# Head scores over all 128 rows, and gate products of 80 columns, in a decoder layer on eight cores

## The edit

The keys are also loaded in a padded form, `kz`: for each head a plane of 128 rows by 512 tokens, in which the 32 rows of the head hold its keys and the other 96 hold zeros, which come from a table in DRAM. Ten loads, each into 32 partitions, write it after the last filter product has been read; the memory is that of the filters' spectra, and later the weighted scores `pmat` are written over it. A score product now contracts over 128 rows with all four heads' queries, a head at a time, and the filler products between the scores are gone. The gates' products have 80 columns of which 16 are used; the keys' share is summed directly in token order, with the biases added by one product, and the evacuation and the turning of the keys' share are gone. GpSimd copies the values into `cv` after the normalisation instead of beside it.

```diff
--- before.py
+++ after.py
@@ -56,6 +56,7 @@
 FF_BANKS = (0, 1, 3, 7)
 RESULTS = (slice(0, 2), slice(2, 3), slice(3, 4))
 FF_AHEAD = 4
+GW = 5 * 2 * NH
 
 
 def second_folds(j, cs):
@@ -136,7 +137,8 @@
     for h in range(NH):
         for c in range(2):
             pick[2 * DH * c + h, h, c], pick[2 * DH * c + DH + h, h, c] = 1.0, 1.0
-    return {"fwd": fwd, "inv": inv, "sums": sums, "diffs": diffs, "fsum": fsum, "moments": moments,
+    zeros = np.zeros((DH, KT, HT - 1, L), np.float32)
+    return {"zeros": zeros, "fwd": fwd, "inv": inv, "sums": sums, "diffs": diffs, "fsum": fsum, "moments": moments,
             "mask": mask, "causal": causal, "heads": heads, "pick": pick}
 
 
@@ -189,9 +191,8 @@
         win = sb("win", [P, KT, 3 * D])
         wout = sb("wout", [P, KT, D])
         wg = sb("wg", [P, 6, 2 * NH])
-        wkv = sb("wkv", [P, KT, 2 * NH])
-        gb = sb("gb", [2 * NH, 1])
-        kvt = sb("kvt", [2 * NH, L])
+        wkv = sb("wkv", [P, 6, 2 * NH])
+        gb = sb("gb", [1, 2 * NH])
         gain = sb("gain", [P, D])
         gain1 = sb("gain1", [P, D])
         b1c = sb("b1c", [P, FT])
@@ -255,6 +256,8 @@
         pb = ExitStack()
         qn = put(pb, "qn", [P, NT, D])
         q_t = put(pb, "q_t", [P, KT, L])
+        pmat = put(pb, "pmat", [P, NH, L])
+        kz = pmat
         th = put(pb, "th", [P, NT, 2 * NH])
         pre = put(pb, "pre", [P, NT, 2 * NH])
         fabs = put(pb, "fabs", [P, NT, NH])
@@ -275,7 +278,6 @@
         bd = put(pb, "bd", [P, KT, NT - 1, GV])
         inter = put(pb, "inter", [P, NT - 1, NH, V1])
         sc = put(pb, "sc", [P, NH, L])
-        pmat = put(pb, "pmat", [P, NH, L])
         num = put(pb, "num", [P, NT, NH, V1])
         sq = put(pb, "sq", [P, NT, NH, DH])
         ng = put(pb, "ng", [P, NT, NH, DH])
@@ -303,7 +305,7 @@
         s_awake, s_ident, s_sign = (sem(n) for n in ("s_awake", "s_ident", "s_sign"))
         s_ldb2, s_ldfs, s_fb0, s_fixed, s_biased = (sem(n) for n in ("s_ldb2", "s_ldfs", "s_fb0", "s_fixed", "s_biased"))
         s_wkv, s_gain, s_floor = sem("s_wkv"), sem("s_gain"), sem("s_floor")
-        s_kvp, s_kvt = sem("s_kvp"), sem("s_kvt")
+        s_kz = sem("s_kz")
         s_feat, s_silu, s_fold = sem("s_feat"), sem("s_silu"), sem("s_fold")
         s_midp, s_mid, s_fs, s_fsa, s_fsv, s_filt, s_filta = (sem(n) for n in (
             "s_midp", "s_mid", "s_fs", "s_fsa", "s_fsv", "s_filt", "s_filta"))
@@ -333,6 +335,10 @@
             "s_x3", "s_xp", "s_xh", "s_xl", "s_fp", "s_fr", "s_fl", "s_fo", "s_ob"))
 
         block = main.enter_context(nc.Block())
+
+        def gate_sums():
+
+            return bank[3][:, 0:NT * GW].rearrange("p (c n) -> p c n", c=NT)[:, :, 0:2 * NH]
 
         def wait_weighed(eng, n):
 
@@ -372,7 +378,7 @@
                          t_in["w2_t"].rearrange("(f p) n -> p f n", p=P)).then_inc(s_w2, 16)
             sp.dma_start(wout[:], t_in["w_out_t"].rearrange("(k p) n -> p k n", p=P)).then_inc(s_wout, 16)
             sp.dma_start(wg[:], t_in["gate_t"].rearrange("(k p) n -> p k n", p=P)).then_inc(s_gate, 16)
-            sp.dma_start(gb[:], t_in["gate_b"].unsqueeze(1), allow_slow_non_contiguous=True).then_inc(s_gate, 16)
+            sp.dma_start(gb[:], t_in["gate_b"].unsqueeze(0)).then_inc(s_gate, 16)
             sp.dma_start(k_t[:], t_in["ctx_t"].rearrange("(k p) t -> p k t", p=P)).then_inc(s_keys, 16)
             sp.dma_start(ctx[:], t_in["ctx"].rearrange("(t p) d -> p t d", p=P)).then_inc(s_ctx, 16)
             sp.dma_start(causal[:], c_in["causal"]).then_inc(s_causal, 16)
@@ -381,6 +387,15 @@
             sp.dma_start(b2c[:], t_in["b2"].partition_broadcast(P)).then_inc(s_late, 16)
             sp.dma_start(b1c[:], t_in["b1"].rearrange("(f p) -> p f", p=P),
                          allow_slow_non_contiguous=True).then_inc(s_late, 16)
+
+            sp.wait_ge(s_fu, 2 * FJ)
+            for r in range(HT):
+                own = kz[r * DH:(r + 1) * DH].rearrange("p (k j) t -> p k j t", k=KT)
+                sp.dma_start(own[:, :, r], t_in["ctx_t"].rearrange("(k r p) t -> r p k t", k=KT, r=HT)[r]).then_inc(s_kz, 16)
+                if r > 0:
+                    sp.dma_start(own[:, :, 0:r], c_in["zeros"][:, :, 0:r]).then_inc(s_kz, 16)
+                if r < HT - 1:
+                    sp.dma_start(own[:, :, r + 1:HT], c_in["zeros"][:, :, r:HT - 1]).then_inc(s_kz, 16)
 
             for i, tiles in enumerate(RESULTS):
                 sp.wait_ge(s_ob, i + 1)
@@ -430,7 +445,8 @@
             pool.dma_start(pick[:], c_in["pick"]).then_inc(s_cast, 16)
             pool.dma_start(mask[:], c_in["mask"]).then_inc(s_cast, 16)
             pool.wait_ge(s_gate, 32)
-            pool.tensor_tensor(wkv[:], wg[:, KT:2 * KT], wg[:, 2 * KT:3 * KT], ALU.add).then_inc(s_wkv, 1)
+            pool.memset(wkv[:, KT:6], 0.0)
+            pool.tensor_tensor(wkv[:, 0:KT], wg[:, KT:2 * KT], wg[:, 2 * KT:3 * KT], ALU.add).then_inc(s_wkv, 1)
 
             pool.wait_ge(s_unf, 1)
             pool.wait_ge(s_va, 2)
@@ -451,6 +467,7 @@
             inverse_root(3, 1, slice(1, 3))
             inverse_root(4, 1, slice(0, NT, 3))
             pool.wait_ge(s_ctx, 16)
+            pool.wait_ge(s_qn, NT)
             pool.tensor_copy(cv[:, :, :, 0:DH], ctx[:].rearrange("p t (h e) -> p t h e", h=NH))
             pool.wait_ge(s_late, 64)
             pool.tensor_scalar(gain1[:], gain[:], 1.0, None, ALU.add).then_inc(s_gain, 1)
@@ -599,15 +616,12 @@
             for i, t in enumerate(UNFOLDED):
                 act.wait_ge(s_gathered, i + 1)
                 act.activation(res2[:, t], bank[PROJECTED_BANKS[i]][:, 0:D], ACT.Copy).then_inc(s_res, 1)
-            act.wait_ge(s_gate, 32)
-            act.wait_ge(s_kvp, 1)
-            act.activation(kvt[:], bank[3][0:2 * NH, :], ACT.Identity, bias=gb[:, 0:1]).then_inc(s_kvt, 1)
 
             for i in range(2):
                 act.wait_ge(s_qtp, 2 * i + 1)
                 act.activation(q_t[:, 0, i * HALF:(i + 1) * HALF], bank[(6, 4)[i]][:, i * HALF:(i + 1) * HALF], ACT.Copy).then_inc(s_qt, 1)
             act.wait_ge(s_gp, 1)
-            act.activation(th[:], bank[3][:, 0:NT * 2 * NH].rearrange("p (c n) -> p c n", c=NT), ACT.Exp, scale=2.0 / CAP).then_inc(s_th, 1)
+            act.activation(th[:], gate_sums(), ACT.Exp, scale=2.0 / CAP).then_inc(s_th, 1)
 
             act.wait_ge(s_fabs, 1)
             act.activation(fexp[:], fabs[:], ACT.Exp, scale=-1.0).then_inc(s_fexp, 1)
@@ -869,24 +883,22 @@
             def gates(c):
 
                 for k in range(KT):
-                    last = pe.matmul(bank[3][:, c * 2 * NH:(c + 1) * 2 * NH], q_t[:, k, c * P:(c + 1) * P], wg[:, k],
-                                     start=False, stop=(k == KT - 1), skip_group_check=True)
+                    last = pe.matmul(bank[3][:, c * GW:(c + 1) * GW], q_t[:, k, c * P:(c + 1) * P],
+                                     wg[:, k:k + 5].rearrange("p a n -> p (a n)"), start=False, stop=(k == KT - 1),
+                                     skip_group_check=True)
                 return last
 
-            def keys_gates():
-
-                pe.wait_ge(s_wkv, 1)
-                pe.wait_ge(s_keys, 16)
+            def gate_biases():
+
+                pe.wait_ge(s_gate, 32)
+                pe.matmul(gate_sums(), ones[0:1], gb[:].unsqueeze(1).to_broadcast([1, NT, 2 * NH]), start=True, stop=False,
+                          skip_group_check=True)
+
+            def keys_gates(c):
+
                 for k in range(KT):
-                    last = pe.matmul(bank[3][0:2 * NH, :], wkv[:, k], k_t[:, k], start=(k == 0), stop=(k == KT - 1))
-                last.then_inc(s_kvp, 1)
-
-            def keys_gates_turned():
-
-                pe.wait_ge(s_kvt, 1)
-                for c in range(NT):
-                    pe.matmul(bank[3][:, c * 2 * NH:(c + 1) * 2 * NH], kvt[:, c * P:(c + 1) * P], ident[0:2 * NH, 0:2 * NH],
-                              start=(c == 0), stop=False, skip_group_check=True)
+                    pe.matmul(bank[3][:, c * GW:(c + 1) * GW], k_t[:, k, c * P:(c + 1) * P],
+                              wkv[:, k:k + 5].rearrange("p a n -> p (a n)"), start=False, stop=False, skip_group_check=True)
 
             forward(1, 0)
             forward(1, 1)
@@ -913,18 +925,21 @@
                     last = pe.matmul(bank[PROJECTED_BANKS[i]][:, 0:D], v2[:, k, t * P:(t + 1) * P], wout[:, k],
                                      start=False, stop=(k == KT - 1))
                 last.then_inc(s_op, 1)
-            keys_gates()
-            stay_awake(1, 7)
+            gate_biases()
+            pe.wait_ge(s_wkv, 1)
+            pe.wait_ge(s_keys, 16)
+            for c in range(NT - 1):
+                keys_gates(c)
 
             for i, t in enumerate(UNFOLDED):
                 if i == 2:
-                    keys_gates_turned()
+                    keys_gates(NT - 1)
                 pe.wait_ge(s_qn, i + 1)
                 for k in range(KT):
```

(30 more changed lines are left out.)

## The program it belongs to

```python
x = x + fft_conv_attention(layernorm(x))          # two orders, W_in, W_out
q, k, v = layernorm(x), ctx, ctx
pre = concat([q, k, v]) @ ifgate_w.T + ifgate_b   # 16 gates for each token
pre = 15 * tanh(pre / 15)
i_pre, f_pre = pre[:, :8], pre[:, 8:]
lf = cumsum(log_sigmoid(f_pre))                   # over tokens, for each head
log_d[t, s] = lf[t] - lf[s] + i_pre[s]            # s <= t, else -inf
m = max_s(log_d);  d_mat = exp(log_d - m)
scores = q_h @ k_h.T / sqrt(32)                   # for each head h
s_mat = scores * d_mat
h = s_mat @ v_h / (max(|sum_s s_mat|, exp(-m)) + 5e-5)
x = x + rmsnorm_per_head(h) * (1 + outnorm_w)
x = x + relu(layernorm(x) @ Q(W1).T + b1) @ Q(W2).T + b2
```

## Where the time went without the edit

| what | before |
|---|---|
| time, median of 3 runs | 125.75 us (124.77 to 126.28) |
| the profiled execution's own time, its slowest core's span | 125.73 us, 123.9 us |
| spans of the eight cores | 117.5 to 123.9 us |
| TensorE busy in products (core 4) | 114.3 us, 92% |
| VectorE, ScalarE, GpSimd busy | 85.0, 54.4, 33.1 us |
| share of TensorE in the chain that ended last | 72% |
| load of the keys, 512 KB, issue to landing | 5.7 us |

### Profiler output for the unedited kernel

The page is one execution under the profiler, slowest core; times in us unless marked ns, Lnnn a source line. Parts: engine busy times, 40 slices in busy tenths (PEclk is TensorE's granted clock), DMA queues, the critical chain, the costliest instruction groups (busy, mean ns, idle before and its releaser), DMA issues.

```text
span 123.9 us, 1861 instructions; the slowest of 8 cores (117.5 to 123.9 us)
## 1 busy us (share of the span) xinstructions
PE 114.3 (92%) x659; PEld 89.8 (72%) x663; DVE 85.0 (69%) x214; ACT 54.4 (44%) x112; POOL 33.1 (27%) x53
## 2 busy tenths in 40 slices
PE   6999999999999979989998899899999579899990
PEld 2544588688885669868377555789999569699980
DVE  4680497298639697989776893447299858973842
ACT  4020530501721695088422066057357048584960
POOL 4220026024256042241730024036040221206100
PEclk9999999999999999999999555589999855999999
DMA  3999999999840000000000000000000000000022
GB/s 89 158 307 310 217 227 293 287 242 261 249 37 0 0 0 5 0 0 0 0 3 0 5 0 3 0 0 0 0 8 0 0 0 0 0 5 0 0 85 85
DMA packets 7649, 8.90 MB, mean 72 GB/s; under 512 B 2516, under 2 KB 6358, under 8 KB 7640
## 3 DMA queue, kind: packets, MB, share of 16 engines
q1 hardware_dynamic: 7200, 8.71, 26.2%
q0 software_dynamic: 288, 0.07, 0.7%
q10 hardware_dynamic: 152, 0.01, 0.1%
HBM read 8.33 MB, written 0.52 MB: 71 GB/s over the span
## 4 chain that ended last, share of the span: by engine, by line
PE 72%; DVE 16%; ACT 5%; issue 4%; POOL 1%; DVEq 1%; ACTq 0%
PE bank L716 7%; PE bank L793 7%; PE bank L1101 6%; PE bank L771 6%; PE bank L947 5%; PE bank L825 4%; PE bank L809 4%; PE bank L757 3%; PE bank L734 3%; PE bank L913 3%; PE bank L836 3%; PE bank L1088 2%; PE bank L1024 2%; PE bank L722 2%; PE bank L872 2%
## 5 line engine op out<-in xcount | busy, mean ns | idle before, releaser
L716 PE MATMUL bank<-awake 128*128 128x512 bf16 x26 | 11.8, 579 | 1.6 <-DVE awake L1133 1.2
L418 POOL TENSOR_TENSOR spec<-prod 128x256 f32<-128x256 f32 x8 | 5.8, 730 | 17.6 <-DVE prod L1227 11.6
L1227 DVE TENSOR_TENSOR prod<-bank,filt 128x512 f32<-128x512 f32 x8 | 5.5, 689 | 6.1 <-ACT filt L528 3.1
L1460 DVE TENSOR_TENSOR ffl<-ff,ffh 128x256 fp32r<-128x256 f32 x16 | 7.0, 460 | 3.9 <-ACT ff L709 3.6
L706 ACT ACTIVATE ffh<-bank,b1c 128x256 fp32r<-128x256 f32 x16 | 7.8, 486 | 3.8 <-PE bank L1088 1.8
L410 POOL TENSOR_TENSOR rstd<-var,half 128x2 f32<-128x2 f32 x6 | 4.5, 758 | 17.9 <-DVE var L1146 17.9
L1477 DVE SCALAR_TENSOR_TENSOR pmat<-bank,sc 128x512 f32<-128x512 f32 x8 | 5.5, 690 | 4.5 <-ACT bank L641 2.8
L1088 PE MATMUL bank<-x3h,w1q 128*128 128x256 f32 x32 | 7.3, 327 | 0.6 <-ACT x3h L692 0.6
L947 PEld LDWEIGHTS bank<-q_t,k_t 32*128 32x128 f32 x64 | 6.3, 288 | 2.1 <-issue 1.3
L709 ACT ACTIVATE ff<-bank,b1c 128x256 f32<-128x256 f32 x16 | 7.8, 485 | 0.0
L1024 PE MATMUL bank<-cv,pmat 128*128 128x33 f32 x64 | 7.7, 271 | 0.0
(11 more groups left out here) (214 smaller groups left out, 276.7 us busy)
## 6 DMA issues: line engine op xcount, KB each, us to landing
w1n<-in_w_t_dram SPq DMA_DIRECT2D x1, 1024.0 KB, 18.8
w2n<-in_w_t_dram SPq DMA_DIRECT2D x1, 1024.0 KB, 21.4
win<-in_w_in_t_dram SPq DMA_DIRECT2D x1, 768.0 KB, 9.3
fwd<-table_fwd_dram SPq DMA_DIRECT2D x1, 768.0 KB, 14.3
inv<-table_inv_dram SPq DMA_DIRECT2D x1, 768.0 KB, 16.9
sums<-table_sums_dram SPq DMA_DIRECT2D x1, 514.0 KB, 7.4
res<-in_x_dram SPq DMA_DIRECT2D x2, 256.0 KB, 3.5
diffs<-table_diffs_dram SPq DMA_DIRECT2D x1, 512.0 KB, 8.1
```

The costliest lines, as they stand in the source:

```text
L418: pool.tensor_tensor(spec[:, g % 2, 0], m[:, 0], m[:, 1], ALU.subtract).then_inc(s_specc, 1)
L716: pe.matmul(bank[where][:], awake[:, 0:P], awake[:], start=True, stop=True)
L1227: dve.tensor_tensor(m[:, 0:2], both, filt[:, o, j:j + FJ + 1:FJ], ALU.mult).then_inc(s_m, 1)
L1460: dve.tensor_tensor(ffl[:, n % 4], ff[:, n % 4], ffh[:, n % 4].bitcast(F32), ALU.subtract).then_inc(s_fl, 1)
```

## Forecast, written ahead of the run

TensorE and its clock were taken to bound the kernel; decays starting 5.2 us sooner, then 43.6 to 44.7 us to the end, plus 1.8 us between span and time, gave 119.4 to 120.5 us; predicted 120.0 us, range 117.8 to 123.0 us.

## Timing with the edit

New time over old: 0.9586, so faster.

| | before | changed |
|---|---|---|
| time, median | 126.00 us (124.77 to 126.28, 4 runs) | 120.54 us (120.34 to 121.78, 4 runs) |
| ratio, 95% interval | | 0.9586 (0.9469 to 0.9703) |
| slowest core's span in the profiled execution | 123.9 us | 118.6 us |
| spans of the eight cores | 117.5 to 123.9 us | 115.7 to 118.6 us |
| filler products on the slowest core (`awake`), records and busy | 26, 11.8 us | 22, 7.9 us |

A forecast was written before the change was run, and what follows sets the result against it.

The forecast's parts named there:

- The time: Whole kernel: core 4 would end at 117.6 to 118.7 us; with 1.8 us between span and time, 119.4 to 120.5 us.
- What bounds the stage: Before the decay products: on slow cores about 4 us are TensorE's backlog at the lower level of its clock.
- The size of the step: Start of the decays: operands ready at about 74.0 us with TensorE there by then, 5.2 us off the start.
- the earlier gates: End of the gates, ahead of the scores: about 1.1 us sooner.
- The step that missed: Score products over all 128 rows: the denser array was expected to hold the clock at its upper level.
- The price of the padded scores: Score products over 128 rows: about 0.11 us a record, 0.9 us a head, some 4.5 us for heads 3 to 7.
- The load: New 2 MB load: can start at 50.5 us, has about 14 us, estimated at most 12 us with ten issues.
- The rival: Loads into 32 partitions land slower, at 72 us: scores 7 us late, about 127 us; slower by over 1% had chance 0.08.

## Review

### Why the prediction was right, and which of its steps missed

**The main cause.** The kernel is 5.5 us faster because TensorE's clock no longer falls to its lower level (1.2 GHz) in the attention: from 64 to 80 us the granted clock is 1.00 on all eight cores, where it was 0.57 to 0.89. Two parts of the change can each hold it, the 80 columns in the gates' products and the score products over 128 rows. With the columns taken back to 16 the changed kernel still took 120.21 us, with the old scores put back in place of the padded ones (over 32 rows, two heads at a time, fillers between) 120.07 us and 119.34 us, and no core fell in any of the three. With both taken back it took 123.13 us against 119.34 us on the same chip, and six cores fell. In the old kernel only the columns are enough by themselves: with nothing but 80 columns in the gates' own products it took 121.25 us against 125.45 us beside it, and the granted clock was 1.00 on all cores.

**The time.** 120.0 us was forecast, 120.54 us measured. The forecast took the cores of the old kernel that lost little to the clock as the picture of what all would become. That held: the two cores shown there were 6.4 us apart, and the eight spans are now within 2.9 us.

**What bounds the stage.** The forecast said that TensorE's backlog at half clock, about 4 us between VectorE's last operand and the first decay product, would go. It went: 0.15 us are left between the two (74.56 and 74.71 us).

**The size of the step.** The decays were to start 5.2 us sooner. From the start of the projection they start 5.4 us sooner (23.55 to 18.13 us), 4.26 us by the clock and 1.16 us by the earlier gates; from the start of the span it is 4.5 us, since the slowest core reached the projection 0.9 us later. The old kernel with 80 columns alone, which needs 19.29 us, parts the two. From the decays to the end 43.6 to 44.7 us were forecast and 43.9 us measured.

**The earlier gates.** 1.1 us was forecast for them, and the stretch from the projection to the gates' end went from 10.34 us to 9.22 us. About half of it is the keys' share: with that alone in token order, the copy still beside the normalisation and 16 columns, the stretch took 9.78 us (on another chip) on a core whose clock was at 1.00 all through it. Core 2 of that kernel:

```profile
57.06 3.72 PE L915 MATMUL bank<-wout,v 128*128 128x256 f32 x16 [0.53 <-DVE v L1272]
...
64.91 1.93 PE L876 MATMUL bank<-wg,q_t 128*128 128x16 f32 x16
```

The rest, 0.56 us, is GpSimd's later copy together with the fillers that were moved. With the copy beside the normalisation two tiles took VectorE 1.50 us; with the copy behind it they took 0.74 us, as the other two tiles always had. Core 4 of the old kernel:

```profile
61.35 1.50 DVE L1159 TENSOR_SCALAR qn<-res,mv,rstd 128x256 f32<-128x256 f32 x2 [0.26 <-POOL rstd L410]
```

Core 0 of the changed one:

```profile
62.22 0.74 DVE L1166 TENSOR_SCALAR qn<-res,mv,rstd 128x256 f32<-128x256 f32 x2 [0.26 <-POOL rstd L425]
```

**The step that missed.** "I expect the denser array to hold the clock at its upper level" was said of the score products over 128 rows; the 80 columns were not in the sum at all. The expectation is half right. Beside the gates' new order (keys' share in token order, GpSimd's copy later, a filler moved to just ahead of the gates) the padded scores do hold the clock without the columns: 120.21 us, and no core fell. Which part of that order helps them wasn't parted. But the gain doesn't hang on them: without them, and with the new gates and the fillers between the scores, the kernel took 120.07 us in one set and 119.34 us in another, where the full change took 120.54 us. Put alone into the old kernel they left 124.88 us in the median, because on six of the eight cores the clock fell while the gates were made or as the first scores began. That the forecast time came out is in part luck: what it named as the only cause is one of two, and would have failed in the old kernel. The padded scores do allow the fillers to go. Without fillers and with 32-row score products the time was 128.79 us, with all 80 columns in place. So each of the two measures covers for the other; the cheap one is enough where the fillers stay, and with it in place the dear one has no time left to win, since VectorE's chain ends last.

**The price of the padded scores.** It was put at some 4.5 us for heads 3 to 7, 0.11 us a record. The 40 records took 4.90 us, 0.12 us each, and they were still done before VectorE's chain.

**The load.** The new load of 2 MB was estimated to land at most 12 us after its start, with about 14 us before it was needed. The estimate was drawn from the keys' 512 KB in 5.7 us, but by bytes alone those make 22.8 us for 2 MB, so it doesn't follow from them. The load was issued from 51.39 us on, and core 0's DMA engines were idle again from 63 us, less than 12 us later; the scores that need it start at 65.64 us. The rival, a load so slow that the scores wait for it, didn't come about. Core 0 in windows (the last two numbers are the DMA share and GB/s):

```profile
56.00:60.00 4.00, 3.47 (x17) 2.96 (x16) 3.78 (x12) 3.30 (x5) 1.03 (x2) 1.00 1.00 209
60.00:64.00 4.00, 4.00 (x32) 3.26 (x30) 3.04 (x11) 1.36 (x4) 2.46 (x3) 1.00 0.65 128
64.00:68.00 4.00, 4.00 (x37) 3.91 (x37) 2.95 (x8) 0.75 (x3) 1.94 (x2) 1.00 0.00 0
```

What stays open is how the clock gate weighs products of few columns against products of few rows. The runs show which kernels fell and which didn't, not the rule.

### What to carry to other kernels

Read the granted clock by stage and by core before the busy share: where some cores of one kernel run a stage at half clock and others don't, the good cores show what the stage is worth at full clock. Small products that take as long with more columns can be widened with columns that nobody reads: sixteen records took 1.93 us with 16 columns and 1.98 us with 80. Here that was enough to hold the clock through the scores behind them, as long as the fillers between the scores stayed. When a change does two things against the same loss, run each alone before the dearer one is kept: here 2 MB of loads and the padded planes could have been left out, with the fillers kept.

### What the runs showed of the hardware

The granted clock fell while TensorE was busy. Core 0 of the old kernel had a product in flight for 8.8 of the 9 us from 56 to 65 us, and in the next microsecond the clock fell. From 64 to 80 us it had one in flight for 15.66 of 16 us, and the clock was at 0.57 on average, which is mostly its lower level. The Trainium skill ("TensorE: Matmul & The Clock Gate", section "What's actually happening") says that a gate passes full or half of the pulses by how busy the array has lately been. The two levels agree with these traces, which have 0.50 and 1.00 in this stage. Busy time as the profile counts it doesn't tell the cases apart: it is 15.66 us of 16 where the clock fell and 15.05 us where it held, with 80 columns in the otherwise old kernel. On that core the clock also held through a wait of 0.74 us.

The fall was not the same on all cores. In one execution of the old kernel three cores fell at about 65 us and were back at about 68 us, and five stayed down until 79 to 81 us; the slowest core sets the time, so the long falls decide.

On one of the three chips there was a third level. In the kernel with only the keys' share changed, core 0 held 0.81 between 20 and 32 us, with dense transform products, long before the stage that was changed (windows of that core):

```profile
20.00:24.00 4.00, 2.89 (x15) 1.86 (x14) 2.26 (x5) 1.68 (x3) 2.76 (x2) 0.81 0.93 256
24.00:28.00 4.00, 4.00 (x19) 2.81 (x18) 3.08 (x7) 0.00 (x0) 0.73 (x1) 0.81 0.88 270
28.00:32.00 4.00, 4.00 (x17) 3.39 (x16) 3.36 (x8) 0.00 (x0) 1.45 (x2) 0.81 0.97 232
...
36.00:38.00 2.00, 2.00 (x11) 1.75 (x10) 0.30 (x1) 0.23 (x1) 1.65 (x5) 1.00 0.17 5
```

The same page of the Trainium skill, in its section "Seeing it yourself", has a peak-current limit of 13/16 of the clock, 1.95 GHz, for a die whose cores run dense products; 13/16 is 0.8125, and the rows agree. It may be one reason why that chip's times stand apart; the old kernel wasn't traced there, so this isn't shown. The execution times of that chip aren't compared with those of the others.
